# Local attention layers: values stationary in column tiles, probabilities divided on VectorE, rotation sums on GpSimd

**Profile.** One profiled execution on the slowest core, in us unless ns is written; L12 is line 12 of the kernel. 1 busy time (PEld: TensorE's weight loads), 2 busy tenths in 40 slices (PEclk: granted clock), 3 DMA queues, 4 the chain that ended last, 5 costly groups with the idle time before them and its releaser, 6 DMA issues.

```text
span 4014.8 us, 54754 instructions
## 1 busy us (share of the span) xinstructions
PE 3303.9 (82%) x20027; PEld 2107.4 (52%) x20027; DVE 2179.5 (54%) x5506; ACT 2094.9 (52%) x4342; POOL 395.0 (10%) x318
## 2 busy tenths in 40 slices
PE   6999999998766588787887887878858888278888
PEld 4666666665444266464564664655633333146665
DVE  3666666664333464664756646647537665743332
ACT  3545545453344366565674656656725667144333
POOL 1000000000000120221211202112111110000000
PEclk9999999998877798998989989989868999688888
DMA  2000000000000000000000000000012110000000
GB/s 60 13 7 9 13 7 13 7 7 11 27 17 9 28 1 17 12 17 12 1 17 12 1 22 7 17 9 6 1 21 33 28 26 3 5 27 3 3 1 27
DMA packets 41585, 55.60 MB, mean 14 GB/s; under 512 B 6653, under 2 KB 35081, under 8 KB 40425
## 3 DMA queue, kind: packets, MB, share of 16 engines
q1 hardware_dynamic: 41032, 51.64, 4.9%
q10 hardware_dynamic: 288, 0.46, 0.1%
HBM read 41.41 MB, written 0.52 MB: 10 GB/s over the span
## 4 chain that ended last, share of the span: by engine, by line
PE 37%; DVE 12%; ACT 11%; issue 7%; POOL 0%; SPq 0%; ACTq 0%; DMA 0%; DVEq 0%; POOLq 0%
PE psum L1969 3%; PE psum L1283 3%; ACT shared L2414 3%; PE psum L263 3%; PE psum L283 3%; DVE shared L2215 2%; PE psum L2035 2%; PE psum L2011 2%; PE psum L2047 2%; ACT shared L2400 2%; PE psum L1231 2%; PE psum L1990 2%; PE psum L2025 1%; DVE shared L2229 1%; PE psum L2049 1%
## 5 line engine op out<-in xcount | busy, mean ns | idle before, releaser
L2414 ACT ACTIVATE shared<-shared 128x128 f32<-128x128 f32 (+1 forms) x768 | 380.5, 498 | 99.5 <-DVE shared L2254 98.7
L2249 DVE CUSTOM_DVE_ANT_0 shared<-psum,const 128x128 f32<-128x128 f32 (+1 forms) x768 | 204.3, 303 | 296.0 <-PE psum L2027 279.2
L845 ACT ACTIVATE shared<-psum 128x512 f32<-128x512 f32 (+1 forms) x256 | 139.8, 546 | 369.0 <-PE psum L656 369.0
L2423 ACT ACTIVATE shared<-psum 128x384 f32<-128x384 f32 x384 | 186.1, 485 | 275.2 <-PE psum L2035 274.8
L742 DVE CUSTOM_DVE_ANT_0 shared<-psum,shared 128x1024 f32<-128x1024 f32 (+1 forms) x256 | 243.3, 988 | 129.3 <-PE psum L636 127.4
L1380 DVE TENSOR_REDUCE shared<-psum 128x1 f32<-128x1024 f32 (+1 forms) x256 | 243.6, 986 | 103.3 <-PE psum L1231 99.5
L1473 ACT ACTIVATE shared<-psum 128x512 f32<-128x512 f32 (+1 forms) x448 | 228.5, 568 | 92.4 <-PE psum L1242 92.0
L636 PE MATMUL psum<-shared 64*128 64x512 f32 (+1 forms) x1024 | 253.6, 531 | 12.7 <-DVE shared L735 11.7
L1900 POOL TENSOR_TENSOR shared<-shared,minus_half 128x16 f32<-128x16 f32 x48 | 139.0, 2895 | 1267.0 <-DVE shared L2232 1267.0
L1969 PE MATMUL psum<-shared 128*128 128x512 f32 x384 | 226.9, 722 | 41.2 <-DVE shared L2215 34.8
L656 PE MATMUL psum<-ident,shared 128*128 128x128 f32 (+1 forms) x1664 | 242.3, 281 | 11.6 <-DVE shared L757 10.9
(11 more groups left out here) (326 smaller groups left out, 6967.5 us busy)
## 6 DMA issues: line engine op xcount, KB each, us to landing
shared<-in_lqkv SPq DMA_DIRECT2D x6, 1536.0 KB, 6.9
shared<-shared SPq DMA_DIRECT2D x366, 25.0 KB
shared<-in_w SPq DMA_DIRECT2D x32, 193.0 KB, 2.4
shared<-in_mask_i SPq DMA_DIRECT2D x4, 800.5 KB, 4.6
shared<-in_ctx SPq DMA_DIRECT2D x4, 768.0 KB
shared<-in_lwo SPq DMA_DIRECT2D x6, 512.0 KB, 4.2
shared<-in_w1e SPq DMA_DIRECT2D x18, 129.0 KB, 2.1
shared<-in_w2e SPq DMA_DIRECT2D x18, 128.0 KB, 2.2
```

Of the source, the lines that this page charges most:

```text
L2414: out = act.activation(k.l_probs[:, h % 4, o:o + w], k.l_masked[:, h % 4, c:c + w], ACT.Exp, bias=k.l_nmax[:, h % 4, t:t + 1], scale=k.l_r ...
```

**Old kernel.**

| what | value |
|---|---|
| median of 3 runs | 4017.7 us (4010.01 to 4028.26) |
| profiled execution, its own time | 4016.65 us |
| its span in the trace | 4014.8 us |
| granted TensorE clock, mean of the span | 0.898 |
| the six local layers in the trace (heads' transposes L2035) | from 1381.5 to 2925.3 us |
| busy in the middle layer window 1904 to 2164 us | TensorE 213.54, weight load 147.90, VectorE 155.62, ScalarE 160.95, GpSimd 43.48 of 260 us |
| ScalarE idle ahead of its copies L2423, waiting for L2035 | 274.8 us |
| VectorE idle ahead of L2249, waiting for L2027 | 279.2 us |

**Task.**

```python
def attn_layer(x, Wqkv, qs, ksc, Wo):
    q, k, v = split(x @ Wqkv)                        # 4 sequences, 16 heads, 256 x 64
    q = l2norm(q) * qs;  k = l2norm(k) * ksc
    q = q * cos * scale + rotate_half(q) * sin * scale
    k = k * cos * inv   + rotate_half(k) * sin * inv
    out = local_attention(q, k, v)                   # softmax over the keys i-32..i
    return out @ Wo
for i in range(6):
    x = attn_layer(shift_tokens(x), ...) + x
    x = ffn_layer(shift_tokens(x), ...) + x
```

**Change tried.** Four things change in the local layers. The product of probabilities and values is taken the other way round: the values (128 keys x 64) are the stationary operand and the transposed probabilities stream; the two heads of a pair write to partitions 0 to 63 and 64 to 127 of one PSUM bank. The result is thereby already transposed, so `out_T` and its copies go, and ScalarE copies one 128x256 block for each pair to `l_oT`. The division moves ahead of the transposes, onto the exponentials in SBUF. The sum of the two rotation products moves from VectorE to GpSimd. Buffers and lags of the steps follow: 8 heads of `l_probs` for 4, 4 of `l_pTs` for 2, two of `l_oT`; transposes run three steps after the scores for two, and the products of a pair five steps after.

```diff
 # GpSimd, rotated
+        for x in range(2):
+            pool.wait_ge(k.l_rot, b * 2 + (x + 1) + FREE)
...
+            pool.tensor_tensor(k.qk_tok[:, x], k.rot1[:, x], k.rot2[:, x], ALU.add).then_inc(k.l_added, 1)
 # TensorE
         def probs_T(n, h):
-            pe.wait_ge(k.l_exp, H + 1 + FREE)
+            pe.wait_ge(k.l_norm, H // 2 + 1 + FREE)
...
         def output(n, h):
-            pe.matmul(o[:, c:c + LD], k.l_pTs[:, h % 2, 0, :], k.l_vt[:, s, 0, v], start=True, stop=True)
-            pe.matmul(o[:, S + c:S + c + LD], k.l_pTs[:, h % 2, 1, :], k.l_vt[:, s, 0, v], start=True, stop=False)
-            pe.matmul(o[:, S + c:S + c + LD], k.l_pTs[:, h % 2, 2, :], k.l_vt[:, s, 1, v], start=False, stop=True)\
-              .then_inc(k.l_pv, 1)
+            pe.wait_ge(k.l_oT_ready, H // 2 + FREE)
+            for block in range(2):
+                for a in range(2):
+                    v, o = slice((h + a) * LD, (h + a + 1) * LD), k.bank(4)[a * LD:(a + 1) * LD, :]
+                    if block == 0:
+                        pe.matmul(o[:, 0:S], k.l_vt[:, n % 2, 0, v],
+                                  k.l_pTs[:, (h + a) % 4, 0:2, :].rearrange("p c q -> p (c q)"), start=True, stop=False)
+                    else:
+                        out = pe.matmul(o[:, P:S], k.l_vt[:, n % 2, 1, v], k.l_pTs[:, (h + a) % 4, 2, :],
+                                        start=False, stop=True)
+            out.then_inc(k.l_pv, 1)
...
-            if step >= 3 and step % 4 != 3:
-                output(*divmod(step - 3, LH))
-            if 2 <= step < LAYER_HEADS + 2:
-                probs_T(*divmod(step - 2, LH))
+            if 3 <= step < LAYER_HEADS + 3:
+                probs_T(*divmod(step - 3, LH))
+            if step >= 5 and step % 2 == 1:
+                output(*divmod(step - 5, LH))
...
-            if 1 <= n < NB:
-                if h in (6, 7, 10, 11):
-                    out_T(n - 1, h // 10, h % 2)
 # VectorE
-                dve.tensor_tensor(k.qk_tok[:, x], k.rot1[:, x], k.rot2[:, x], ALU.add).then_inc(k.l_added, 1)
...
-        def divided(n, g):
-            dve.wait_ge(k.l_pv, i * (NB * LH) + (n * LH + 4 * g + 4) + FREE)
-            dve.reciprocal(k.l_inv[:], k.l_sums[:, :, 4 * g:4 * g + 4]).then_inc(k.l_inv_ready, 1)
...
+        def divided(n, h):
+            pair = (i * (NB * LH) + (n * LH + h)) // 2
+            dve.wait_ge(k.l_exp, 2 * pair + 2 + FREE)
+            dve.reciprocal(k.l_inv[:, pair % 2], k.l_sums[:, :, h:h + 2]).then_inc(k.l_inv_ready, 1)
+            dve.wait_ge(k.l_inv_ready, pair + 1)
+            for o, w, t in ((0, K0, 0), (S + P - K1, K1, 1)):
+                probs = k.l_probs[:, h % 8:h % 8 + 2, o:o + w]
+                out = dve.tensor_tensor(probs, probs, k.l_inv[:, pair % 2, t, :, None].to_broadcast([P, 2, w]), ALU.mult)
+            out.then_inc(k.l_norm, 1)
...
             if n < NB:
                 masked_max(n, h)
+            if step >= 2 and step % 2 == 0:
+                divided(*divmod(step - 2, LH))
 # ScalarE
+        def outputs(n, h):
+            pair = (i * (NB * LH) + (n * LH + h)) // 2
+            act.wait_ge(k.l_pv, pair + 1 + FREE)
+            act.activation(k.l_oT[:, n % 2, h // 2, :], k.bank(4)[:, 0:S], ACT.Copy).then_inc(k.l_oT_ready, 1)
...
+            if step >= 6 and step % 2 == 0:
+                outputs(*divmod(step - 6, LH))
+            if 3 <= step < LAYER_HEADS + 3:
+                copy_probs(*divmod(step - 3, LH))
...
-            if 1 <= n < NB and h in (6, 7, 10, 11):
-                out_T(n - 1, h // 10, h % 2)
```

More of the change, by code:

```diff
@@ L462, in setup_gpsimd @@
 def setup_gpsimd(pool, k):
-    for sem in (k.l_rn, k.a_fill):
+    for sem in (k.l_rn, k.l_added, k.a_fill):
         pool.sem_inc(sem, FREE)
@@ L503, in setup_vector @@
     for sem in (k.scores_taken, k.out_ready, k.ln_done, k.fill_ready, k.moe_acc, k.l_hT, k.l_tab, k.l_rot,
-                k.l_res, k.l_taken, k.l_norm, k.l_fres, k.l_qh, k.l_sum, k.l_added, k.a_taken, k.a_odd, k.a_q, k.a_o):
+                k.l_res, k.l_taken, k.l_norm, k.l_fres, k.l_qh, k.l_sum, k.a_taken, k.a_odd, k.a_q, k.a_o):
         dve.sem_inc(sem, FREE)
@@ L511, in setup_scalar @@
 def setup_scalar(act, k):
-    for sem in (k.probsT_ready, k.probs_ready, k.ctxT_ready, k.moe_act, k.l_exp, k.l_sq, k.l_pT, k.l_v, k.l_tr, k.a_even, k.a_v):
+    for sem in (k.probsT_ready, k.probs_ready, k.ctxT_ready, k.moe_act, k.l_exp, k.l_sq, k.l_pT, k.l_v, k.l_tr, k.l_oT_ready, k.a_even, k.a_v):
         act.sem_inc(sem, FREE)
@@ L1897, in rotated @@
         b = i * (2 * NB) + (2 * n + t)
+        for x in range(2):
+            pool.wait_ge(k.l_rot, b * 2 + (x + 1) + FREE)
+            if n or t:
+                last = tr_at(n, 0, x, 1) if t else tr_at(n - 1, 1, x, 1)
+                pool.wait_ge(k.l_tr_psum, i * L_TR + (last + 1) + FREE)
+            pool.tensor_tensor(k.qk_tok[:, x], k.rot1[:, x], k.rot2[:, x], ALU.add).then_inc(k.l_added, 1)
         half = lambda shape: k.minus_half[:, 0:1].to_broadcast(shape)
@@ L1915, in heads @@
     return ap.rearrange("p (h d) -> p h d", d=LD)
-L_TR = 12 * NB
+L_TR = 8 * NB
 def tr_at(n, t, x, g):
[L1929 to L1936, removed]
+    return 8 * n + 4 * t + 2 * x + g
 LAYER_HEADS = NB * LH
@@ L1992, in transposes @@
             out.then_inc(k.l_tr_psum, 1)
[L1994 to L2000, removed]
         def out_projection(n):
@@ L2008, in out_projection @@
             bank = k.bank(5 if n < NB - 1 else 0)
-            pe.wait_ge(k.l_tr, i * L_TR + epi_at(n, 1, 1) + 1 + FREE)
+            pe.wait_ge(k.l_oT_ready, i * (NB * LH // 2) + (n + 1) * (LH // 2) + FREE)
             for c in range(INNER // P):
-                out = pe.matmul(bank[:, 0:S], k.l_wo[:, c, :], k.l_oT[:, c, :], start=(c == 0),
+                out = pe.matmul(bank[:, 0:S], k.l_wo[:, c, :], k.l_oT[:, n % 2, c, :], start=(c == 0),
                                 stop=(c == INNER // P - 1))
@@ L2031, in probs_T @@
             H = i * (NB * LH) + (n * LH + h)
-            pe.wait_ge(k.l_exp, H + 1 + FREE)
+            pe.wait_ge(k.l_norm, H // 2 + 1 + FREE)
             pe.wait_ge(k.l_pT, H - 1 + FREE)
             for c in range(3):
-                out = pe.transpose(k.bank(2 + h % 2)[:, c * P:(c + 1) * P], k.l_probs[:, h % 4, c * P:(c + 1) * P],
+                out = pe.transpose(k.bank(2 + h % 2)[:, c * P:(c + 1) * P], k.l_probs[:, h % 8, c * P:(c + 1) * P],
                                    k.ident[:])
@@ L2040, in output @@
             H = i * (NB * LH) + (n * LH + h)
-            pe.wait_ge(k.l_pT, H + 1 + FREE)
+            pe.wait_ge(k.l_pT, H + 2 + FREE)
             if h == 0:
                 pe.wait_ge(k.l_v, i * (2 * NB) + 2 * (n + 1) + FREE)
-            if h % 4 == 0:
-                pe.wait_ge(k.l_norm, i * (4 * NB) + (4 * n + h // 4) + FREE)
-            v, o, c, s = slice(h * LD, (h + 1) * LD), k.bank(4), (h % 4) * LD, n % 2
-            pe.matmul(o[:, c:c + LD], k.l_pTs[:, h % 2, 0, :], k.l_vt[:, s, 0, v], start=True, stop=True)
-            pe.matmul(o[:, S + c:S + c + LD], k.l_pTs[:, h % 2, 1, :], k.l_vt[:, s, 0, v], start=True, stop=False)
-            pe.matmul(o[:, S + c:S + c + LD], k.l_pTs[:, h % 2, 2, :], k.l_vt[:, s, 1, v], start=False, stop=True)\
-              .then_inc(k.l_pv, 1)
+            pe.wait_ge(k.l_oT_ready, H // 2 + FREE)
[9 more added lines that the diff above has]
+            out.then_inc(k.l_pv, 1)
         def mean(half):
@@ L2093, in layer @@
             return
-        for step in range(LAYER_HEADS + 3):
+        for step in range(LAYER_HEADS + 4):
             n, h = divmod(step, LH)
@@ L2117, in layer @@
                     transposes(n + 1, 1, (h - 12) // 2, h % 2)
-            if 1 <= n < NB:
-                if h in (6, 7, 10, 11):
-                    out_T(n - 1, h // 10, h % 2)
-                if h == 13:
-                    out_projection(n - 1)
+            if 1 <= n < NB and h == 13:
+                out_projection(n - 1)
             if n == NB - 1:
@@ L2131, in layer @@
                     hidden_out(0)
[L2132 to L2139, removed]
+            if step == LAYER_HEADS + 1 and not last:
+                qk(NB, 0, 0)
         if not last:
@@ L2313, in layer @@
             return
-        for step in range(LAYER_HEADS + 4):
+        for step in range(LAYER_HEADS + 1):
             n, h = divmod(step, LH)
-            if step >= 7 and (step - 7) % 4 == 0:
-                divided(*divmod((step - 7) // 4, LH // 4))
             if n < NB:
                 masked_max(n, h)
+            if step >= 2 and step % 2 == 0:
+                divided(*divmod(step - 2, LH))
             if n < NB - 1:
@@ L2404, in transposes @@
             copy_T(tr_at(n, t, x, g), (k.l_qT, k.l_kT)[x][:, n % 2], t, g)
-        def out_T(n, t, g):
-            copy_T(epi_at(n, t, g), k.l_oT, t, g)
         def exps(n, h):
@@ L2411, in exps @@
             act.wait_ge(k.l_max_ready, H + 1)
-            act.wait_ge(k.l_pT_psum, H - 3 + FREE)
```

(27 more changed lines are left out.)

**Outcome.** The kernel now needs 1.1% more time.

The changed kernel took 4057.31 us, median of 4 runs (4053.84 to 4065.03), beside 4013.86 us for the kernel before on the same chip: a ratio of 1.0112, 95% interval 1.009 to 1.0135. It is 1.1% slower, where 4.7% faster was forecast. Of the 48.4 us between the traced executions (spans 4063.2 and 4014.8), 30 lie between the first scores of the six layers and the block behind them (1619.9 for 1589.8), at a granted TensorE clock of 0.91 in both. The rest lies from that block to the end, where both kernels have the same instructions: 1067.2 us at a granted clock of 0.824 for 1048.6 at 0.837.

The account below looks back on a forecast made before the run. TensorE was taken to set the pace, busy 213.54 of 260 us. Of its 370 us saved, 210 were counted as time, less 20 for GpSimd: 190 us less, 3828 us, range 3710 to 3950.

Parts of the forecast that it names:

- TensorE loses about 370 us of work: Local layers' products: 481 us of old products and 66 of result transposes go, 177 us for 192 pairs come.
- Somewhat over half of that comes as time, 210 us: Of TensorE's 370 us, 210 shorten the kernel, as waits for ScalarE and VectorE take over and feed-forward tails stay.
- VectorE level: In the local layers VectorE loses rotation sums, 113 us, and old division, 85, and gains 205 us of new division.
- Level work on VectorE costs nothing: VectorE's exchanged work in the local layers was counted as level, with no time of its own subtracted from the gain.
- GpSimd costs 15 to 30 us at the layers' ends: Rotation sums, about 2.2 us each on GpSimd, hidden inside heads' steps, delay keys and transposes at each layer's end.
- The feed-forward tails stay: The feed-forward tails remain, one reason why not all of TensorE's 370 us was counted as time; no size given.
- The way to the other side named in the forecast: Division on in-order VectorE stalls TensorE every sequence, late GpSimd sums stall transposes: about 4080 us; chance of slower 0.09.

**Why the prediction was wrong.**

The main cause of the outcome: the chain of waits and work moved onto VectorE. Four sequences of 16 heads make a layer; in the first three VectorE also rotates the queries and keys of the next one, and there it had no slack for what was put on it, although it was busy only 74% of the time. The division, moved from the products (128 columns a head) onto the probabilities (288), gave back nearly all the time that the turned products won. With the sums of the two rotation products on VectorE, leaving the division out brought 4009.67 down to 3913.33 us, 96 us, against a gain of 101 us over the kernel before that the turned products make without any division. With the sums on GpSimd the kernel took 47.6 us more (4057.31 with them there, 4009.67 without), and that, not the division alone, made it slower than before. (Of the 48 us between the traces of the two kernels, 18.6 lie behind the layers, in the same instructions at a lower granted clock, 0.824 for 0.837; 30 lie in the layers.)

- **TensorE loses about 370 us of work: wrong, the first step that failed.** It added the busy times of three lines of products, 481 us, and of the result's transposes, 66, and took 177 off for the new products. Matmuls that follow each other overlap in the trace, so that the busy times of groups in a row count the same time twice over. Counted from each start to the next, or to its own end where that comes first, the old products held TensorE for 299.5 us and the transposes for 52.5; the new products held it for 176.2, which the forecast of 177 had well. The saving is 176 us, not 370. Some of it went again, as the transposes of the probabilities held TensorE for 196.1 us where it was 173.1, and those of queries and keys for 127.1 where it was 101.2; all in all its busy time fell by 105.9 us.
- **Somewhat over half of that comes as time, 210 us: too large by its base.** With the division left out and the sums on VectorE, 101 us came; with the division in, 4.7 (4009.67 for 4014.4). That 101 of 176 is again somewhat over half is luck: that run has no division at all, and the forecast's share was of a kernel with one.
- **VectorE level: wrong.** The forecast set the new division against the old one and the sums that leave VectorE. The division was sized rightly, 205 us forecast and 207 measured, and so were the 113 us taken away. Put at nothing was that a sum on GpSimd holds VectorE: 96 sums held 96 small instructions, for 157 us in all, more than was freed. VectorE's busy time rose by 135.2 us; without the holds it would have been 22 us below the kernel before.
- **Level work on VectorE costs nothing: wrong as well.** In the third layer VectorE's work in the first three sequences rose by only 8 us (110.07 to 118.04, with the sums back on it), and the stretch shrank by 4.8 us (163.30 to 158.50) where TensorE's busy time in it fell by 20.2. Without the division it shrank by 17.7. The gain was booked against one engine, and the other was nearly as long a part of the path.
- **GpSimd costs 15 to 30 us at the layers' ends: wrong in place and size.** A sum took 2.35 us, where 2.2 was forecast. The tail between layers is 46.4 us with them on GpSimd and 46.6 with them on VectorE; the cost, 9.4 us a layer in the traces, lies within the heads' steps of the first three sequences, where the forecast called them hidden.
- **The feed-forward tails stay: right in effect.** From the last transposes of a layer to the next layer's scores it took 46.4 us for 53.4, but from these scores to the first transposes 10.0 us for 3.6, as the transposes come a step later; together 56.4 for 57.0.
- **The way to the other side named in the forecast was nearly the one taken,** a VectorE held between exponentials and transposes and late sums behind it. It was given 4080 us and 9 chances in 100, and 4057.31 came. It saw the division as a stall in the chain, though. With the division done and not awaited, the time fell by only 15 of 96 us, to 3994.74, and in the traces only 2.5 us of that lie in the layers: it is mostly the work on the engine. And where it had the sums stall the transposes behind them, they stalled VectorE's own small instructions.

The sums alone on GpSimd in the kernel before cost 20 us, 4033.92 for 4014.4; in the changed kernel without division 35, 3948.35 for 3913.33; with it 47.6. What GpSimd holds up is dearest where the chain runs through VectorE: 34.9 of 160.4 us of the first three sequences in the kernel before, 65.8 of 159.5 in the changed one with its sums on VectorE.

Open is how the division's 81 us of work divide: the chain shows the division's own instructions with 11.7 us a layer and longer stretches of the masked maxima behind it, 17.4 for 7.2 us, but no run parts the two.

**What to carry to other kernels.**

Before an engine's saving is summed from groups of matmuls, check it against starts in the timeline, since groups in a row overlap; three rows of 160 us were 300 us of TensorE here. When work leaves the busiest engine, look up the next one in the very stretch: VectorE was busy for 110 of 163 us there, 67%, although the page's average over the span says 54%, and it took the chain over before it was full. Before work is handed to GpSimd, look for what VectorE runs meanwhile: here each of the 96 sums held one VectorE instruction, for up to 1.8 us on a 0.16 us instruction, 157 us of holds for 113 us of work taken away. And the lag of the steps is worth a run of its own: the changed kernel with its sums on VectorE and its transposes one step later took 3961.72 us, 1.3% less than the kernel before, where without that step it was level (4009.67).

**What the runs showed of the hardware.**

- A GpSimd sum of 1024 columns (2.35 us) holds VectorE instructions of 2 and of 16 elements until it ends: the one with two SBUF inputs up to 1.97 us, the one with a single SBUF input and two immediates up to 1.31 us. Masked maxima from PSUM and SBUF that started within the same sums took 0.32 us as ever (72 of them), and reciprocals of 4 elements 0.17 (54). By the Trainium skill, "SBUF — State Buffer", section "Who interferes with whom", a VectorE instruction with two SBUF inputs is blocked by a GpSimd instruction that reads SBUF and came first, and the single-input form can take a mode that uses both ports. The 72 and the 24 held ones agree with this.
- Not every GpSimd instruction holds VectorE. The power of 16 columns (exponent -0.5, of the heads' sums of squares) lasts 2.90 us and also reads SBUF, and in the changed kernel 75 of the same two-input scalings started within one; they took 0.161 to 0.165 us. The same section of the Trainium skill has the holder keep the ports for the whole instruction; the measurement decides here. Why this one does not hold them is open, and the cost is to be read from the trace for the operation in question.
- Two column tiles of 64 cost TensorE what they would if they ran side by side: in the changed kernel a matmul of 256 columns with weights 64 wide held it for 0.136 us, one of 256 columns with weights 128 wide (the output projection) for 0.266. Four of 256 columns and four of 128 held it for 176.2 / 192 = 0.92 us a pair of heads, where twelve of 64 columns, each with its own 128x128 weights, held it for 299.5 / 192 = 1.56.
- The granted clock differs between executions of the same instructions: from the block behind the local layers to the end it was 0.836 or 0.837 in four of the eight traces and 0.822 to 0.824 in the other four, and that stretch took 1048.6 to 1049.5 us or 1066.9 to 1067.4. A difference of 18 us between single executions of two kernels can be this alone.
